# Layer norm's eps as two empty groups of the aggregated statistics, and a new static order, in an attention and feed-forward kernel on eight cores

### What does this kernel compute?

```python
def _layernorm(x, axis=-1, eps=1e-05):
    m = jnp.mean(x, axis=axis, keepdims=True)
    v = jnp.var(x, axis=axis, keepdims=True)
    return (x - m) / jnp.sqrt(v + eps)

# x: 16 sequences of 256 tokens, 128 wide
xn = _layernorm(x)
s = decoder_attention(xn)      # one head, masked, tanh of a 256 -> 128 projection
# two layers, each:
#   h = shift_token(x); q, k, v = h @ wqkv, 8 heads of 64; q, k normalized, scaled, rotated
#   x = x + local_attention(q, k, v) @ wo          (windows of 64, one window back)
#   h = layernorm(shift_token(x), eps 1e-5) * g + b
#   a, g = split(h @ w1 + b1); x = x + (a * gelu(g)) @ w2 + b2
g = silu(two_layers(xn))
return x + s * g
```

### What does the change do?

The statistics of a layer norm are twelve numbers a row instead of six. The last six are two groups, each of count 0 and mean 0 and with D * EPS / 2 as its sum of squares, written once at the start; `bn_aggr` merges them with the measured ones. POOL's addition, its buffer and its semaphore are gone, and the power reads the variance. Every step of the static order has a new place.

```diff
-        stats = sb("stats", [P, NT + TILES, 6])
+        stats = sb("stats", [P, NT + TILES, 12])
         mean_var = sb("mean_var", [P, NT + TILES, 2])
-        var_eps = sb("var_eps", [P, NT + TILES])
...
             def inverse_std(i):
                 pool.wait_ge(aggregated, i + 1)
-                pool.tensor_scalar(var_eps[:, i:i + 1], mean_var[:, i, 1:2], EPS, None, ALU.add).then_inc(var_made, 1)
-                pool.wait_ge(var_made, i + 1)
-                pool.tensor_tensor(rstd[:, i:i + 1], var_eps[:, i:i + 1], minus_half[:, 0:1],
+                pool.tensor_tensor(rstd[:, i:i + 1], mean_var[:, i, 1:2], minus_half[:, 0:1],
                                    ALU.pow).then_inc(rstd_made, 1)
...
             dve.memset(act_set[:], 0.0)
+            extra = stats[:, :, 6:12].rearrange("p i (g k) -> p i g k", k=3)
+            dve.memset(extra[:, :, :, 0:2], 0.0)
+            dve.memset(extra[:, :, :, 2:3], D * EPS / 2)
...
-                dve.bn_stats(stats[:, u, :], x_in[:, u, :]).then_inc(in_measured, 1)
+                dve.bn_stats(stats[:, u, 0:6], x_in[:, u, :]).then_inc(in_measured, 1)
...
-                dve.bn_stats(stats[:, NT + n, :], ffn_banks(n)[0][:, 0:D]).then_inc(ffn_measured, 1)
+                dve.bn_stats(stats[:, NT + n, 0:6], ffn_banks(n)[0][:, 0:D]).then_inc(ffn_measured, 1)
```

`dve.bn_aggr(mean_var[:, i, :], stats[:, i, :])` itself stands as before. Of the order, the lists of which the prediction speaks (a list has one place for each tile, `up` and `gelu` three for each tile, `tanh` one for each sequence):

```diff
-        "down": [250, 301, 363, 420, 514, 565, 570, 593],
+        "down": [243, 305, 364, 420, 511, 553, 587, 590],
-        "exp_table": [423],
+        "exp_table": [2],
-        "exps_even": [141, 191, 220, 305, 366, 432, 470, 513],
-        "exps_odd": [146, 198, 227, 311, 370, 437, 475, 519],
+        "exps_even": [150, 198, 248, 307, 368, 425, 470, 507],
+        "exps_odd": [157, 202, 256, 312, 380, 442, 473, 512],
-        "tanh": [468, 507],
+        "tanh": [187, 291],
-        "gelu": [235, 241, 246, 285, 294, 298, 347, 349, 358, 402, 405, 413, 494, 497, 509, 541, 544, 552, 555, 561,
-        567, 584, 587, 591],
+        "gelu": [230, 235, 240, 285, 294, 296, 347, 357, 359, 409, 410, 417, 482, 496, 498, 538, 547, 549, 569, 572,
+        580, 582, 585, 588],
-        "ffn_add": [256, 313, 369, 424, 518, 571, 574, 596],
+        "ffn_add": [247, 311, 369, 423, 514, 556, 592, 595],
-        "gated_sum": [537, 579, 582, 599],
+        "gated_sum": [525, 576, 598, 599],
-        "inverse_std": [16, 22, 80, 91, 209, 263, 314, 375, 446, 517, 533, 568],
+        "inverse_std": [18, 26, 80, 100, 217, 266, 326, 384, 459, 521, 544, 564],
```

More of the change, by code:

```diff
@@ L50 @@
 ORDER = {
[L51 to L72, removed]
-        "down": [250, 301, 363, 420, 514, 565, 570, 593],
-        "keep_busy_late": [588, 589, 592, 595],
-        "exp_table": [423],
-        "round_weights": [171, 243, 253],
@@ L77 @@
[L77 to L88, removed]
@@ L89 @@
-        "exps_even": [141, 191, 220, 305, 366, 432, 470, 513],
-        "exps_odd": [146, 198, 227, 311, 370, 437, 475, 519],
-        "p_copy_even": [160, 204, 251, 324, 389, 448, 485, 525],
-        "p_copy_odd": [163, 210, 264, 333, 393, 455, 487, 532],
-        "tanh": [468, 507],
-        "o_copy": [187, 237, 291, 355, 426, 480, 505, 550],
-        "norm_copy": [217, 276, 327, 388, 467, 529, 546, 578],
-        "gelu": [235, 241, 246, 285, 294, 298, 347, 349, 358, 402, 405, 413, 494, 497, 509, 541, 544, 552, 555, 561,
@@ L118 @@
-        "hidden": [239, 244, 249, 286, 299, 300, 350, 360, 361, 406, 416, 417, 500, 501, 510, 545, 548, 554, 556,
-        566, 569, 586, 590, 594],
-        "ffn_add": [256, 313, 369, 424, 518, 571, 574, 596],
-        "half_answer": [531, 576, 577, 598],
-        "gated_sum": [537, 579, 582, 599],
-        "inverse_std": [16, 22, 80, 91, 209, 263, 314, 375, 446, 517, 533, 568],
-        "split_weights": [201, 247, 268],
-        "k_sum": [63, 135, 190, 240, 318, 368, 407, 477],
-        "k_inverse": [56, 144, 180, 230, 279, 356, 400, 463],
@@ L127 @@
[L127 to L134, removed]
@@ L135 @@
-        "in_aggregate": [13, 18, 75, 81],
-        "ffn_aggregate": [206, 261, 312, 373, 443, 516, 530, 564],
+        "keep_busy": [1, 3, 4, 5, 6, 7, 8, 9, 10, 11, 13, 15, 17, 19, 20, 21, 23, 25, 28, 30, 32, 33, 34, 35, 38, 39,
+        41, 42, 43, 44, 45, 46, 48, 55, 57, 59, 60, 61, 65, 83, 87, 89, 91, 93, 95, 97, 98, 109, 120, 127],
+        "x_transpose": [27, 49, 101, 119, 251, 314, 372, 426],
+        "k_project": [36, 68, 122, 162, 272, 334, 387, 443],
+        "q_project": [50, 75, 110, 134, 261, 327, 383, 437],
@@ new lines @@
+        "dec_tokens": [67, 155],
+        "dec_query": [84, 132],
+        "v_project": [62, 102, 149, 218, 310, 367, 415, 477],
+        "dec_scores": [99, 172],
+        "dec_transpose": [116, 188],
+        "q_transpose": [113, 152, 192, 252, 316, 381, 432, 481],
+        "dec_context": [145, 195],
+        "k_transpose": [128, 170, 214, 268, 332, 395, 446, 492],
+        "scores": [139, 181, 239, 295, 345, 403, 458, 497],
+        "p_transpose_even": [160, 203, 255, 320, 377, 435, 474, 516],
@@ new lines @@
+        "p_transpose_odd": [167, 209, 265, 324, 392, 451, 483, 520],
+        "apply_values": [175, 223, 279, 339, 407, 466, 504, 530],
+        "output": [200, 246, 300, 358, 440, 494, 523, 548],
+        "shift": [207, 258, 315, 373, 453, 508, 537, 555],
+        "norm_transpose": [222, 275, 337, 390, 465, 529, 558, 570],
+        "up": [226, 229, 236, 281, 284, 293, 342, 354, 356, 398, 400, 413, 472, 487, 489, 533, 542, 546, 565, 568,
+        577, 579, 581, 584],
+        "down": [243, 305, 364, 420, 511, 553, 587, 590],
@@ new lines @@
+        "keep_busy_late": [536, 560, 571, 574],
+        "exp_table": [2],
+        "round_weights": [141, 178, 185],
+        "token_shift": [29, 51, 104, 124, 254, 317, 375, 431],
+        "k_square": [40, 76, 129, 174, 287, 341, 401, 456],
+        "dxw_copy": [70, 164],
+        "q_square": [58, 85, 115, 144, 267, 333, 391, 441],
+        "dq_copy": [90, 143],
+        "dec_masks": [63],
+        "v_copy": [73, 112, 154, 232, 321, 376, 436, 500],
+        "win_masks": [96],
+        "dec_exps": [107, 180],
@@ new lines @@
+        "dpT_copy": [126, 191],
+        "q_copy": [118, 161, 208, 260, 325, 389, 438, 488],
+        "k_copy": [133, 173, 219, 274, 335, 399, 452, 495],
+        "exps_even": [150, 198, 248, 307, 368, 425, 470, 507],
+        "exps_odd": [157, 202, 256, 312, 380, 442, 473, 512],
+        "p_copy_even": [166, 213, 264, 328, 385, 447, 484, 524],
+        "p_copy_odd": [171, 216, 271, 331, 397, 454, 493, 526],
+        "tanh": [187, 291],
+        "o_copy": [194, 241, 298, 355, 433, 490, 517, 545],
@@ new lines @@
+        "norm_copy": [224, 277, 338, 394, 468, 532, 561, 575],
+        "gelu": [230, 235, 240, 285, 294, 296, 347, 357, 359, 409, 410, 417, 482, 496, 498, 538, 547, 549, 569, 572,
+        580, 582, 585, 588],
+        "silu_tanh": [522, 557, 593, 596],
+        "in_stats": [12, 14, 69, 71],
+        "in_norm": [22, 31, 88, 106],
+        "hT_rest": [257, 323, 379, 434],
+        "tables": [37, 53, 165, 179],
+        "k_rope": [56, 108, 140, 186, 292, 353, 406, 471],
+        "k_sums": [47, 82, 135, 206, 299, 349, 421, 460],
@@ new lines @@
+        "k_clip": [52, 92, 137, 210, 304, 366, 427, 463],
+        "q_sums": [74, 114, 131, 153, 273, 336, 402, 444],
+        "dec_bias": [78, 168],
+        "q_clip": [79, 121, 138, 158, 276, 348, 405, 448],
+        "q_rope": [64, 94, 123, 159, 278, 340, 396, 449],
+        "dec_max": [103, 177],
+        "dec_inverse": [130, 197],
+        "dec_add": [151, 201],
+        "max_even": [146, 193, 244, 303, 363, 414, 464, 505],
+        "max_odd": [148, 199, 249, 308, 371, 428, 469, 506],
+        "x_add": [204, 253, 313, 370, 445, 499, 528, 554],
@@ new lines @@
+        "ffn_stats": [211, 262, 318, 378, 455, 515, 540, 559],
+        "ffn_norm": [221, 270, 330, 388, 462, 527, 551, 567],
+        "hidden": [234, 237, 242, 289, 301, 306, 352, 361, 362, 411, 412, 419, 486, 501, 503, 543, 550, 552, 573,
+        578, 583, 586, 589, 591],
+        "ffn_add": [247, 311, 369, 423, 514, 556, 592, 595],
+        "half_answer": [519, 563, 594, 597],
+        "gated_sum": [525, 576, 598, 599],
+        "inverse_std": [18, 26, 80, 100, 217, 266, 326, 384, 459, 521, 544, 564],
@@ new lines @@
+        "split_weights": [176, 220, 269],
+        "k_sum": [66, 136, 189, 225, 302, 365, 416, 479],
+        "k_inverse": [54, 147, 196, 250, 309, 374, 430, 467],
+        "q_inverse": [86, 125, 169, 238, 280, 350, 408, 450],
+        "q_sum": [72, 111, 156, 231, 288, 344, 404, 461],
+        "q_norm": [105, 142, 183, 245, 297, 360, 422, 475],
+        "k_norm": [117, 163, 205, 259, 319, 386, 439, 485],
+        "add_b2": [212, 286, 329, 393, 491, 502, 531, 566],
+        "inverse_sums": [182, 227, 282, 343, 418, 476, 509, 534],
@@ L137 @@
+        "norm_values": [184, 228, 283, 346, 424, 478, 510, 535],
+        "o_transpose": [190, 233, 290, 351, 429, 480, 513, 539],
+        "in_aggregate": [16, 24, 77, 81],
```

(2 more changed lines are left out.)

### What does the profiler show before the change?

The page is one execution under the profiler, slowest core; times in us unless marked ns, Lnnn a source line. Parts: engine busy times, 40 slices in busy tenths (PEclk is TensorE's granted clock), DMA queues, the critical chain, the costliest instruction groups (busy, mean ns, idle before and its releaser), DMA issues.

```text
span 117.0 us, 3182 instructions; the slowest of 8 cores (116.6 to 117.0 us)
## 1 busy us (share of the span) xinstructions
PE 107.7 (92%) x1122; PEld 85.8 (73%) x1122; DVE 79.7 (68%) x221; ACT 87.5 (75%) x217; POOL 78.5 (67%) x87
## 2 busy tenths in 40 slices
PE   5999999999997999999899999989699999989780
PEld 4665756767896878789788888769488977878650
DVE  1439896992966855599739955895992184555762
ACT  4044699499796799929997999899849979982440
POOL 0507999999999998789848993995999102501200
PEclk9999999999999999999999999999999999999998
DMA  3799995310000001200000004000000021000010
GB/s 70 170 282 305 306 284 177 109 34 0 8 0 0 6 0 42 49 6 3 0 0 6 0 3 91 8 0 0 0 6 0 0 59 38 0 22 6 3 45 22
DMA packets 3887, 6.32 MB, mean 54 GB/s; under 512 B 558, under 2 KB 1966, under 8 KB 3872
## 3 DMA queue, kind: packets, MB, share of 16 engines
q1 hardware_dynamic: 3872, 6.12, 18.9%
HBM read 4.79 MB, written 0.26 MB: 43 GB/s over the span
## 4 chain that ended last, share of the span: by engine, by line
PE 42%; POOL 29%; ACT 10%; DVE 9%; issue 7%; DVEq 0%; ACTq 0%; POOLq 0%
PE psum L1136 6%; POOL k_rnorm L455 6%; POOL q_rnorm L461 6%; PE psum L915 4%; POOL qa L467 4%; POOL ka L486 4%; POOL ka L480 3%; PE psum L1067 3%; ACT prob L584 3%; PE psum L950 3%; POOL qa L473 3%; PE psum L1084 3%; PE psum L1046 2%; PE psum L1075 2%; POOL wqkv_lo L449 2%
## 5 line engine op out<-in xcount | busy, mean ns | idle before, releaser
L584 ACT ACTIVATE prob<-psum,nmax 128x128 f32<-128x128 f32 x64 | 17.5, 387 | 1.7 <-DVE nmax L787 1.5
L455 POOL TENSOR_TENSOR k_rnorm<-k_ssq_c,minus_half 128x8 f32<-128x8 f32 x8 | 13.1, 1643 | 6.7 <-DVE k_ssq_c L748 6.7
L1136 PE MATMUL psum<-hnT,w_sb 128*114 128x128 f32 (+1 forms) x96 | 13.8, 280 | 0.7 <-ACT hnT L608 0.7
L461 POOL TENSOR_TENSOR q_rnorm<-q_ssq_c,minus_half 128x8 f32<-128x8 f32 x8 | 13.2, 1645 | 0.1
L1136 PEld LDWEIGHTS psum<-hnT,w_sb 128*114 128x114 f32 (+1 forms) x96 | 11.5, 178 | 2.0 <-ACT hnT L608 1.2
L945 PE MATMUL psum<-wqkv_sb,hT 128*128 128x512 f32 x24 | 12.4, 609 | 0.0
L440 POOL TENSOR_SCALAR var_eps<-mean_var 128x1 f32<-128x1 f32 x12 | 2.7, 222 | 14.4 <-DVE mean_var L699 14.4
L620 ACT ACTIVATE gl<-psum,b_sb 114x128 f32<-114x128 f32 (+1 forms) x24 | 8.5, 367 | 4.5 <-PE psum L1136 4.2
L467 POOL TENSOR_TENSOR qa<-qa,qb 128x512 f32<-128x512 f32 x8 | 10.2, 1270 | 1.9 <-DVE qb L771 1.9
L787 DVE TENSOR_REDUCE nmax<-psum 128x4 f32<-128x512 f32 x16 | 10.4, 681 | 1.0 <-PE psum L1037 1.0
L836 DVE SCALAR_TENSOR_TENSOR hidT<-psum,b_sb,gl 114x128 f32<-114x128 f32 (+1 forms) x24 | 7.9, 345 | 3.8 <-ACT gl L620 3.5
(11 more groups left out here) (130 smaller groups left out, 303.2 us busy)
## 6 DMA issues: line engine op xcount, KB each, us to landing
wqkv_sb<-in_wqkv SPq DMA_DIRECT2D x6, 256.0 KB, 9.5
v_mid<-v_sb SPq DMA_DIRECT2D x8, 130.0 KB, 2.3
w_sb<-in_w SPq DMA_DIRECT2D x1, 682.0 KB
wo_sb<-in_wo SPq DMA_DIRECT2D x1, 512.0 KB, 10.2
late_sb<-in_late SPq DMA_DIRECT2D x1, 450.5 KB, 9.1
decode_sb<-in_decode SPq DMA_DIRECT2D x1, 448.0 KB, 7.2
rotate_sb<-in_rotate SPq DMA_DIRECT2D x2, 192.0 KB, 5.2
w_sb<-in_w SPq DMA_DIRECT2D x1, 342.0 KB
```

Source lines behind the costliest of these rows:

```text
L455: pool.tensor_tensor(k_rnorm[:, n % NT, :], k_ssq_c[:, n % 2], minus_half[:], ALU.pow).then_inc(k_rnorm_ready, 1)
L461: pool.tensor_tensor(q_rnorm[:, n % NT, :], q_ssq_c[:, n % 2], minus_half[:], ALU.pow).then_inc(q_rnorm_ready, 1)
L584: ins = act.activation(prob[:, n % 2, e, j * P:(j + 1) * P], S[e][:, j * P:(j + 1) * P], ACT.Exp, bias=nmax[:, n % 2, e, j:j + 1])
L1136: ins = pe.matmul(bank[0:H, cols], w1_sb[:, l, f], hnT[:, n % 2], start=True, stop=True)
```

### How fast was the old version?

| what | value |
|---|---|
| time, three runs | 119.25, 119.48, 119.98 us; median 119.48 us |
| span of the profiled execution, slowest core | 117.0 us (no time of its own is given for it) |
| spans of the eight cores | 116.6 to 117.0 us, granted TensorE clock 0.996 to 1.000 |
| busy: PE, ACT, DVE, POOL | 107.7 (92%), 87.5 (75%), 79.7 (68%), 78.5 us (67%) |
| the chain that ended last, shares | PE 42%, POOL 29%, ACT 10%, DVE 9%, issue 7% |

### What happened to the run time?

Slower: a run takes 5.8% more time than it did.

| | before | after |
|---|---|---|
| time, median (five runs each) | 119.48 us | 126.58 us |
| ratio after to before, 95% interval | | 1.0576, 1.0532 to 1.0619 |
| profiled execution: its time, span of the slowest core | span 117.0 us | 125.89 us, span 124.1 us |
| spans of the eight cores | 116.6 to 117.0 us | 122.6 to 124.1 us |
| busy: PE, ACT, DVE, POOL | 107.7, 87.5, 79.7, 78.5 us | 109.7, 89.8, 81.6, 75.9 us |

The changed kernel is 5.8% slower. The granted TensorE clock was 0.993 to 1.000 on the cores of the profiled execution, for 0.996 to 1.000 before, so the clock explains next to nothing of it. POOL does 2.6 us less; PE, ACT and DVE do 2.0, 2.3 and 1.9 us more. None of these is near 7.1 us. The time is mostly in waits, then, and their place has to be found.

What follows compares the result with a forecast made beforehand. POOL's back-to-back chain was taken to bound up to about 46 us, then PE with ACT and DVE between; 119.48 - 0.81 - 0.1 + 0.1 + 0.5 + 0.4 = 119.57, less about 0.8, gave 118.8 us, range 117.5 to 120.4.

Steps and rivals of the forecast that it cites:

- GpSimd loses an addition and a handover of 0.27 us: Layer norms on POOL's chain up to about 46 us: three of twelve eps additions go, 0.81 us gained together.
- The last tile's 0.1 us: Last tile: the addition took 0.22 us, but DVE was itself busy until then, so the gain is near 0.1 us.
- The longer aggregation and the fills: DVE: two short fills at the start and aggregation of twelve elements a row for six, costing 0.1 us on the path.
- A round of exponentials now stands between two rounds of gelu: First layer, ACT: twelve table loads against ten, 1.28 us each; 0.5 us of the added 2.56 reaches the path.
- The strongest way to the other side: Both added loads fall on the path, the double tail costs its full 0.58 us, the idle time stays: 122.0 us.
- The early exponential table and the earlier tanh: On ACT, the exponential table loaded early and the tanh placed earlier give back little; no size given.
- Tiles 6 and 7 finish together: At the end, two DVE operations of tile 6, 0.29 us each, fall into the tail; 0.4 us net cost.
- The new order closes 0.8 us of the idle time in GpSimd's stretch: POOL's stretch: the new order closes about 0.8 us of its own idle time, 1.15 us in one piece.

### Why was the prediction wrong?

The change was forecast at 118.8 us, range 117.5 to 120.4 us; it took 126.58 us, 5.8% slower than before.

**The main cause.** The new static order puts seven of ScalarE's table switches between exponentials and gelu at places where ScalarE reaches them before their data is there. The load (1283 ns) then starts only when the awaited semaphore comes, so idle time and load follow one another, and PE and VectorE wait behind the load. ScalarE was idle 9.1 us in all ahead of those seven, and six of them are on the chain that ended last; with one load that stood behind no wait, that chain carries seven loads, 9.0 us, for one before. With a one-element activation of the coming function put ahead of each wait, and nothing else changed, the kernel took 120.74 us for 126.58 us. The same edit in the kernel before left it where it was (119.75 us against 119.52 us, ratio 0.9997). With tanh in gelu's place, so that no table changes (the output is then another), the kernel with the new order took 119.33 us and the one with the old order 118.84 us: the changes of table cost one 7.2 us and the other 0.7 us.

Point by point:

- *GpSimd loses an addition and a handover of 0.27 us, three of them in its busy stretch, 0.81 us, and 0.1 us at the last tile.* The size was read rightly, the worth was not. With the new statistics under the old order the kernel took 119.36 us, ratio 0.9984 (0.9947 to 1.0021). GpSimd gained 0.68 us over two layer norms, then waited 0.25 us for VectorE's clipped sums at 24 us and 0.59 us, for 0.27 us before, for weights rounded by ScalarE at 44.7 us, and at 46 us stood as far from its first power as before (36.15 for 36.17 us). The prediction took the chain up to 46 us for GpSimd's alone (it starts there at 9.4 us). With the additions gone the chain that ended last goes through PE with 61% of the span and through GpSimd with 8%, for 42% and 29% before, in the same time: two paths were about equally long, and shortening one gains little. The last tile's 0.1 us was not taken by itself.
- *The longer aggregation and the fills cost 0.1 us.* Nothing speaks against it: the aggregation took 205 ns for 182 ns, the two fills 98 and 78 ns, and the kernel with them was no slower.
- *A round of exponentials now stands between two rounds of gelu; twelve loads for ten, and 0.5 of the added 2.56 us reaches the path.* This is the step that failed. The count was right. The 0.5 us was a price for the two loads that were added, while the new order had given all eleven switches new places, and ScalarE now reached seven of them before their data was there. Measured, the switches cost 7.2 us, for 0.7 us in the old order. The profile of before showed that ScalarE had hardly been idle ahead of its loads, 0.2 and 0.1 us ahead of eight of them; this was taken as what a load is like here and not as something the old order had arranged. The strongest way to the other side was priced with the same two loads, 122.0 us (its own terms add up to 121.8 us), and so stopped 4.6 us short.
- *The early exponential table and the earlier tanh give back little.* For the table it was worse than that. In the old order an explicit one-element exponential took the 1.28 us of load at 76.61 us, well ahead of tile 5's exponentials at 79.26 us and off the chain. In the new order this load stands between a gelu and tile 5's exponentials and is on the chain in full, at 83.01 us, though it waited for nothing. The earlier tanh was not tested by itself.
- *Tiles 6 and 7 finish together, 0.4 us net.* In size plausible: from the start of the last inverse deviation to the last instruction it was 9.05 us after and 8.45 us before. No run took this part by itself.
- *The new order closes 0.8 us of the idle time in GpSimd's stretch.* This failed too. The 1.15 us that it was taken from, "issue" at 21.93 us of the chain before, was no idle time. GpSimd was at work then:

```profile
21.85 1.27 POOL L480 TENSOR_TENSOR ka<-ka,kb 128x512 f32<-128x512 f32 x1
```

From 9 to 46 us GpSimd was idle for 1.5 us before and for 3.1 us after (busy 35.5 and 33.9 us of 37). With no change of table the two kernels are within about 0.5 us of each other, the one with the new order the slower. Without this term the forecast would have been 119.6 us, still 7 us short.

The Trainium skill, in "ScalarE: Activation LUTs", section "Step-by-step: what each stage is for", says that the compiler has placed the load right before the activation that needs it. The trace agrees, and adds where the wait stands: the load at 46.17 us began 0.07 us after the maximum that its activation waits for. The same page of the Trainium skill, section "Table sets: the hidden batching unit", advises to batch calls by set. The new order does so less than the old, by two switches, but the runs show that the number is the small part: eleven switches cost 7.2 us or, with the loads ahead of the waits, about 1.4 us (120.74 against 119.33 us). In its section "What ACT_TABLE_LOAD costs" the same page of the Trainium skill gives 1283 ns for the load, as here, and about 1380 ns of drain beside it. Here a load started 0.01 us after the activation before it, and the activation behind it started 0.02 us after its end (load 45.18 to 46.46, activation at 46.48 us), and the measurement decides.

Three things stay open. The first is the 1.4 us between the new order with its loads ahead of the waits and the same order without changes of table. It may be the loads' own length, since the chain of the former still holds three of them, 3.8 us, or the eleven added activations. The second is whether the eps change gains in the new order: the new order alone stood at 1.0648 (1.0612 to 1.0683) and with the eps change at 1.0576 (1.0532 to 1.0619), but the two did not run side by side. The third is what decides whether a load starts ahead of its activation's wait. The load at 53.02 us did, and its activation, with one wait in the program, waited 0.41 us after it; the seven late loads belong to activations with two waits.

### What carries over to other kernels?

Where an engine with switchable tables runs a static order, look at the idle time ahead of each table load before you look at the number of loads. A load behind a wait that is on the chain adds its whole length to the chain. A one-element activation of the coming function ahead of the wait lets load and wait pass together, 5.8 us here. It helps only where there is a wait: a load that stands right between two activations on the chain stayed on it (83.01 us in the changed kernel, 96.69 us in the kernel before). There an earlier place for the load is the thing to try; in the old order an explicit exponential took one at 76.61 us, off the chain. When an order is made anew, every small cost that the old one had hidden has to be priced again; and a saving on a back-to-back engine should be followed to the next release that comes just in time.

### What did the runs show of the hardware?

A table load took 1283 ns in every place and every run. It can stand behind the wait of the activation that it serves: idle time of 1.1 to 1.6 us came before seven of the eleven loads of the changed kernel, and 0.1 us in all before each of the two groups when an activation that waits for nothing stood ahead. It need not: the load at 53.02 us ran first and its activation waited 0.41 us behind it. The one-element activation itself took 0.20 us and the next one started 0.11 us after its start (46.48 and 46.59 us); eight of them in the kernel before did not show in its time (0.9970 to 1.0024). Tanh needed no load of its own, either between exponentials (32.43 us in the changed kernel) or between gelus (55.45 us). The aggregation of statistics took 182 ns for six elements a row and 205 ns for twelve.
